# Cached keys turned through DRAM and VectorE blocks instead of on TensorE

## What was changed

- The cached keys no longer pass TensorE. SyncE writes the key half of `kv_raw` to a DRAM scratch and reads it back with four DMAs into `k_blocks`, 32 partitions each, so that a position's 128 values lie as four pieces of 32 on four groups of partitions. VectorE transposes the 32x32 blocks (`v.transpose`) into `k_turned`, from which the splits read.
- The gather is issued three steps ahead instead of two, once the key half has been written to DRAM; the indices of all groups are computed at the start.
- The rope of the new key moves from VectorE to GpSimd, and its norm is split from that of q, which now runs at the start of the next step.
- The last head's probabilities are normalised on ScalarE.
- The splits of the weights are dealt out by chunk: GpSimd and ScalarE take chunks 0 and 3 of `wqkv` and 0 and 1 of `wo`; VectorE makes both parts of the others.
- The order changes on ScalarE (three of the squares of q go behind the split of k) and on VectorE (the reciprocals of heads 1 and 3 come later).
- The adapter rows have four slots of their own.

```diff
@@ SyncE
+            def turn_pages(s):
+                slot = s % 2
+                sp.wait_ge(kv_in[slot], arrived(s))
+                sp.dma_start(k_bounce[slot], kv_raw[:, slot, :, 0:D]).then_inc(k_out[slot], 16)
+                sp.wait_ge(k_out[slot], arrived(s))
+                if s:
+                    sp.wait_ge(kcT_done, s)
+                blocks = k_bounce[slot].rearrange("(u r) t (i a) -> i (r t) u a", u=NPP, a=PSIZE)
+                for i in range(PGRP):
+                    sp.dma_start(k_blocks[i * PSIZE:(i + 1) * PSIZE].rearrange("p (u a) -> p u a", a=PSIZE), blocks[i]).then_inc(k_in, 16)
...
             for b in (EARLY, EARLY + 1):
                 sp.dma_start(xT_b[b], xT[b]).then_inc(xT_in[b], 16)
+            turn_pages(0)
             sp.wait_ge(angles_ready, 1)
...
+            turn_pages(1)
+            turn_pages(2)
             sp.wait_ge(lin_done, B)
             sp.dma_start(wo_raw[:], wo[0]).then_inc(wo_in, 16)
-            for g in range(1, HK):
...
+            for s in range(HK * B - 3):
+                g, b = s // B, s % B
+                if g < HK - 1 and b == 0:
...
+                    sp.dma_start(wqkv_raw[:], wqkv[g + 1]).then_inc(wqkv_in, 16)
+                if g < HK - 1 and b == 2:
...
+                    sp.dma_start(wo_raw[:], wo[g + 1]).then_inc(wo_in, 16)
+                turn_pages(s + 3)
@@ TensorE
-            def transpose_cache(a, b):
-                pe.wait_ge(kv_in[b % 2], gathered(a, b))
-                for t in range(CT):
-                    mm = pe.transpose(ps_r[:, MISC, t * P:(t + 1) * P], kv_raw[:, b % 2, t, 0:D], eye[:])
-                mm.then_inc(kcT_done, 1)
...
                     if project_next:
-                        transpose_cache(s + 1, bn)
                         project_q(bn, g + 1 if bn == 0 else None)
@@ ScalarE
+            def normalise(s, h):
+                act.wait_ge(invsum_ready, s * REP + h + 1)
+                nc.scalar.mul(prob[:, h], prob[:, h], inv_sum[:, h:h + 1]).then_inc(prob_act, 1)
...
                     if project_next:
                         copy_q(s + 1)
-                        square_q(s + 1, bn)
                     exp(s, b, 2)
                     exp(s, b, 3)
-                    if project_next:
+                    normalise(s, 3)
+                    if project_next:
...
                         copy_kv(s + 1, bn)
+                        square_k(s + 1, bn, squares)
+                        square_q(s + 1, bn, (0,), squares)
...
                     split_p(s, 4)
                     if project_next:
                         split_k(s + 1, bn)
+                        square_q(s + 1, bn, (1, 2, 3), squares)
@@ VectorE
+            def transpose_cache(a, b):
+                dve.wait_ge(k_in, PGRP * 16 * (a + 1))
+                if a:
+                    dve.wait_ge(kc_lo, a)
+                v.transpose(k_turned[:].rearrange("p (t u r) -> p u r t", t=CT, u=CT * CT),
+                            k_blocks[:].rearrange("p (u r t) -> p u r t", u=CT * CT, t=CT)).then_inc(kcT_done, 1)
...
                     maximum(s, b, 0)
                     if finish_before:
                         split_o(s - 1)
+                    if project_next:
+                        transpose_cache(s + 1, bn)
                     maximum(s, b, 1)
                     inverse(s, 0)
-                    if b == 1:
-                        split_wo(g, (2, 3))
                     if project_next:
                         cache_lo(s + 1, bn)
-                    inverse(s, 1)
                     maximum(s, b, 2)
                     maximum(s, b, 3)
+                    inverse(s, 1)
                     if project_next:
                         rope_q2(s + 1, bn)
                     inverse(s, 2)
+                    inverse(s, 3)
                     if project_next:
                         rope_q3(s + 1)
-                    inverse(s, 3)
-                    if project_next:
                         split_vnew(s + 1, bn)
-                        rope_k(s + 1, bn)
@@ GpSimd
+                    if s:
+                        rms_q(s, b)
+                    if b == B - 1 and not last:
+                        split_wqkv(g + 1, (1,))
                     if project_next:
                         if not (first and b == 0):
                             pool.wait_ge(pv_done, s * NT)
                         split_v(s + 1, bn)
+                    if gather_next:
+                        if s == 0:
+                            pool.wait_ge(idx_step, HK - 1)
+                        pool.wait_ge(k_out[(s + 1) % 2], arrived(s + 1))
+                        pool.wait_ge(vc_ready, (s + 2) * 2)
+                        gather(s + 3)
                     normalise(s, 0)
+                    if project_next:
+                        rope_q1(s + 1, bn)
                     normalise(s, 1)
-                    if project_next:
-                        rope_q1(s + 1, bn)
                     normalise(s, 2)
-                    normalise(s, 3)
-                    if project_next:
-                        rms_of(s + 1, bn)
+                    if project_next:
+                        rope_k(s + 1, bn)
+                        rms_k(s + 1, bn)
+                    if b == 0:
+                        split_wo(g)
                     if b == B - 2 and not last:
-                        split_wqkv(g + 1)
+                        split_wqkv(g + 1, (0,))
```

More of the change, by code:

```diff
@@ L52 @@
 WARM = 14
+POOL_CHUNKS = (0, 3)
+DVE_CHUNKS = (1, 2)
+HALF_O = REP // 2
 TWO_PI = 2 * np.pi
@@ L94, in cond_resid_kernel @@
         idx_f = sb("idx_f", [P, B])
-        idx = sb("idx", [P, B], I32)
+        idx = sb("idx", [P, HK, B], I32)
+        k_blocks = sb("k_blocks", [P, L])
+        k_turned = sb("k_turned", [P, L])
         table_diff = sb("table_diff", [P, B, CT - 1])
@@ L145, in cond_resid_kernel @@
         b_idx = sb("b_idx", [P, B], I32)
[L146 to L149, removed]
+        NB = 4
+        h_all = sb("h_all", [P, P])
+        b_all = sb("b_all", [P, HID])
+        h_b = [h_all[slot * PSIZE:slot * PSIZE + R + 1] for slot in range(NB)]
+        b_b = [b_all[slot * PSIZE:slot * PSIZE + R + 1] for slot in range(NB)]
         lw, lw_hi, lw_lo = wo_raw, wo_hi, wo_lo
@@ L171, in cond_resid_kernel @@
         key_pos = wo_raw[:, 0]
+        squares_0 = [rot2[:, h * D:(h + 1) * D] for h in range(1 + REP)]
+        squares = [b_all[:, h * D:(h + 1) * D] for h in range(REP)] + [h_all[:]]
+        k_bounce = nc.dram_tensor("k_bounce", (2, P, CT, D), F32).ap()
         kv_quads = kv.rearrange("(r t) n -> r (t n)", t=CT)
@@ L188, in cond_resid_kernel @@
         dve_step = sem("dve_step")
-        ss_biased = sem("ss_biased")
-        idx_step = sem("idx_step")
+        ss_q_biased = sem("ss_q_biased")
+        ss_k_biased = sem("ss_k_biased")
+        k_out = [sem("k_out0"), sem("k_out1")]
+        k_in = sem("k_in")
         angles_ready = sem("angles_ready")
@@ L197, in cond_resid_kernel @@
         kv_idx_ready = sem("kv_idx_ready")
+        idx_step = sem("idx_step")
         pos_permuted = sem("pos_permuted")
@@ L214, in cond_resid_kernel @@
         wqkv_lo_pool = sem("wqkv_lo_pool")
+        wqkv_hi_dve = sem("wqkv_hi_dve")
         wqkv_lo_dve = sem("wqkv_lo_dve")
         wo_hi_ready = sem("wo_hi_ready")
-        wo_lo_ready = sem("wo_lo_ready")
+        wo_lo_pool = sem("wo_lo_pool")
+        wo_hi_dve = sem("wo_hi_dve")
+        wo_lo_dve = sem("wo_lo_dve")
         projq_done = sem("projq_done")
@@ L224, in cond_resid_kernel @@
         vnew_lo = sem("vnew_lo")
-        sq_ready = sem("sq_ready")
-        rs_ready = sem("rs_ready")
+        sq_q_ready = sem("sq_q_ready")
+        sq_k_ready = sem("sq_k_ready")
+        rs_q_ready = sem("rs_q_ready")
+        rs_k_ready = sem("rs_k_ready")
         q_cos = sem("q_cos")
@@ L229, in cond_resid_kernel @@
         qrot_ready = sem("qrot_ready")
+        k_rope_step = sem("k_rope_step")
         k_roped = sem("k_roped")
@@ L247, in cond_resid_kernel @@
         invsum_ready = sem("invsum_ready")
-        prob_ready = sem("prob_ready")
+        prob_pool = sem("prob_pool")
+        prob_act = sem("prob_act")
         pT_done = sem("pT_done")
@@ L264, in over_groups, with arrived @@
                 group(g, g == 0, g == HK - 1)
-        def gathered(a, b):
-            return (a - b) * 8 + (b // 2 + 1) * 16
+        def arrived(s):
+            return 16 * (s // 2 + 1)
         def split3(pe, o, w_hi, w_lo, m_hi, m_lo, first, last):
@@ L351, in lora_out @@
                 pe.wait_ge(h_ready, b + 1)
-                pe.matmul(lin_bank[b], h_b[:, b % 4], b_b[b % NB], start=False, stop=True).then_inc(lin_done, 1)
+                pe.matmul(lin_bank[b], h_b[b % NB], b_b[b % NB], start=False, stop=True).then_inc(lin_done, 1)
             def transpose_x1(b):
@@ L364, in project_q @@
                     if group is not None:
-                        lo_ready = wqkv_lo_pool if k < HALF_K else wqkv_lo_dve
```

(142 more changed lines are left out.)

59 lines of the change are left out of this document (20 added, 39 removed).

## What the kernel has to compute

```
x = x + linear(x) + lora(x, adapter)
q = rope(rmsnorm(x @ Wq.T)); k = rope(rmsnorm(x @ Wk.T)); v = x @ Wv.T
k_all = concat([k_cache[block_table], k]); v_all = concat([v_cache[block_table], v])
scores = q @ k_all.T * SCALE, masked where a cached key is past cache_seqlens
probs = softmax(scores)
x = x + (probs @ v_all) @ Wo.T
```

## The kernel as it stood

| | |
|---|---|
| median of 3 runs | 1176.83 us |
| profiled execution, its time | 1176.42 us |
| profiled execution, its span | 1174.2 us |
| TensorE busy | 1159.9 us (99%) |
| VectorE busy | 929.5 us (79%) |
| ScalarE busy | 758.1 us (65%) |
| GpSimd busy | 698.0 us (59%) |
| granted TensorE clock, mean | 0.994 |
| DMA packets | 16696, 64.17 MB, mean 55 GB/s |

### Its profile

One profiled execution on the slowest core, in us unless ns is written; L12 is line 12 of the kernel. 1 busy time (PEld: TensorE's weight loads), 2 busy tenths in 40 slices (PEclk: granted clock), 3 DMA queues, 4 the chain that ended last, 5 costly groups with the idle time before them and its releaser, 6 DMA issues.

```text
span 1174.2 us, 19768 instructions
## 1 busy us (share of the span) xinstructions
PE 1159.9 (99%) x6892; PEld 1022.2 (87%) x6892; DVE 929.5 (79%) x2308; ACT 758.1 (65%) x2017; POOL 698.0 (59%) x765
## 2 busy tenths in 40 slices
PE   9899999999999999999999999999999999999997
PEld 7578888888888888898888889888888888888886
DVE  7688778877888878887788777888788877887875
ACT  3366657766766667666577567666666666775663
POOL 6656557655665657565575556755575655755651
PEclk9799999999999999999999999999999999999999
DMA  6231112111022001111112110220112111011100
GB/s 204 82 140 59 37 37 82 63 37 37 18 91 72 22 34 63 64 54 37 37 72 73 37 36 20 90 73 18 37 43 71 67 37 37 19 37 55 38 27 27
DMA packets 16696, 64.17 MB, mean 55 GB/s; under 512 B 2131, under 2 KB 2387, under 8 KB 14550
## 3 DMA queue, kind: packets, MB, share of 16 engines
q0 software_dynamic: 9728, 34.08, 9.5%
q1 hardware_dynamic: 6726, 28.58, 6.5%
q10 hardware_dynamic: 144, 0.26, 0.1%
HBM read 60.82 MB, written 2.10 MB: 54 GB/s over the span
## 4 chain that ended last, share of the span: by engine, by line
PE 92%; DVE 3%; DMA 2%; POOL 1%; ACT 1%; issue 1%; SPq 0%; POOLq 0%; DVEq 0%
PE ps_r L272 12%; PE ps_r L273 12%; PE ps_r L274 12%; PE ps_s L418 12%; PE ps_o L272 6%; PE ps_s L272 6%; PE ps_o L274 6%; PE ps_o L273 6%; PE ps_s L274 6%; PE ps_s L273 6%; PE ps_r L380 2%; PE ps_r L387 2%; DMA kv_raw<-xT 1%; DVE prob L816 1%; POOL prob L972 1%; PE ps_r L392 1%
## 5 line engine op out<-in xcount | busy, mean ns | idle before, releaser
L936 POOL TENSOR_SCALAR prob<-prob,inv_sum 128x640 f32<-128x640 f32 x256 | 245.8, 965 | 238.2 <-DVE inv_sum L827 238.2
L816 DVE CUSTOM_DVE_ANT_0 prob<-ps_s,mask 128x640 f32<-128x640 f32 x256 | 209.6, 819 | 169.1 <-PE ps_s L274 169.1
L577 ACT ACTIVATE prob<-prob,neg_max,rs 128x640 f32<-128x640 f32 x256 | 236.5, 924 | 104.4 <-DVE neg_max L822 93.6
L586 ACT ACTIVATE pT_hi<-ps_s 128x512 fp32r<-128x512 f32 x256 | 139.4, 600 | 127.1 <-PE ps_s L418 127.1
L272 PE MATMUL ps_r<-wqkv_hi,x1T_hi 128*128 128x512 f32 (+1 forms) x512 | 179.2, 350 | 0.0
L274 PE MATMUL ps_r<-wqkv_hi,x1T_lo 128*128 128x512 f32 (+1 forms) x512 | 173.6, 339 | 0.0
L273 PE MATMUL ps_r<-wqkv_lo,x1T_hi 128*128 128x512 f32 (+1 forms) x512 | 172.9, 338 | 0.0
L681 DVE TENSOR_TENSOR pT_lo<-ps_s,pT_hi 128x512 fp32r<-128x512 f32 x256 | 164.4, 684 | 7.0 <-ACT pT_hi L586 1.7
L418 PEld LDWEIGHTS ps_s<-eye,prob 128*128 128x128 f32 x1280 | 147.5, 140 | 21.4 <-POOL prob L936 2.8
L418 PE MATMUL ps_s<-eye,prob 128*128 128x128 f32 x1280 | 161.8, 273 | 1.5 <-POOL prob L936 1.1
L272 PE MATMUL ps_s<-kT_hi,qT_hi 128*128 128x320 f32 x512 | 158.3, 309 | 1.1 <-DVE row_max L816 0.6
(11 more groups left out here) (168 smaller groups left out, 2730.3 us busy)
## 6 DMA issues: line engine op xcount, KB each, us to landing
wqkv_raw<-wqkv SPq DMA_DIRECT2D x8, 1536.0 KB, 7.3
wo_raw<-wo SPq DMA_DIRECT2D x8, 1024.0 KB, 4.9
out<-acc SPq DMA_DIRECT2D x8, 256.0 KB, 2.0
wo_raw<-WT SPq DMA_DIRECT2D x4, 256.0 KB, 4.3
acc<-x SPq DMA_DIRECT2D x1, 1024.0 KB, 5.6
kv_raw<-kv,idx POOLq DMA_INDIRECT x64, 4.4
acc<-x SPq DMA_DIRECT2D x4, 256.0 KB, 3.6
acc<-xT SPq DMA_DIRECT2D x3, 256.0 KB, 5.3
```

Source lines behind the costliest of these rows:

```text
L577: nc.scalar.activation(prob[:, h], prob[:, h], ACT.Exp, scale=rs[:, b % 2, h:h + 1], bias=neg_max[:, h:h + 1], accum_out=row_sum[:, h:h + ...
L586: nc.scalar.activation(pT_tiles[t][0], ps_s[:, t % 4], ACT.Copy).then_inc(p_hi, 1)
L816: v.tensor_tensor_reduce(out=prob[:, h].rearrange("p (a n) -> p a n", a=2), in0=ps_s[:, 2 * (h % 2):2 * (h % 2) + 2, 0:NH], in1=mask[:, b] ...
L936: q.tensor_scalar(prob[:, h], prob[:, h], inv_sum[:, h:h + 1], 1.0, ALU.mult, ALU.mult).then_inc(prob_ready, 1)
```

## Forecast, written ahead of the run

TensorE was taken to bound the kernel. From 1176.8 us, 27.5 us of key transposes were subtracted and 2 us added back for start and order, giving 1151 us, with a range of 1142 to 1185 us.

## Measured

New time over old: 1.0101, so slower.

The changed kernel takes 1187.75 us (median of 4 runs, 1186.57 to 1190.3), the kernel before beside it 1176.49 us. The ratio is 1.0101, with a 95% interval of 1.0087 to 1.0115: slower by 1.0%.

A forecast was written before the change was run, and what follows sets the result against it.

The forecast's parts named there:

- TensorE sets the pace: Whole kernel: TensorE busy 1159.9 of 1174.2 us, with 92% of the chain of waits; only what leaves it gains time.
- the key transposes that leave it cost 0.43 us a step: TensorE, each cached key tile: four transposes take 0.35 us of its stream and delay the next start another 0.08 us.
- The term of 27.5 us: TensorE's key transposes: 64 times 0.43 us saved, all of it on the path.
- no new wait of size: Helper engines: added work stays off the path as long as it fits, so no sizeable new wait was expected.
- The last normalisation finishes earlier on ScalarE: Last head's probabilities: on GpSimd the last two normalisations ran 2.15 us, ending at 612.19; ScalarE should finish the last earlier.
- The block transpose takes an estimated 0.7 us on VectorE: VectorE, cached keys: a 128x512 block transpose was put at 0.7 us, like its other passes of that size.
- 1 to 3 us given back: Start and order: 1 to 3 us lost, as the key bounce is queued ahead of other loads.
- The rival, keys that come late through DRAM, at 1550 us: DRAM bounce: 2048 pieces at 0.18 us make 23 us a step, VectorE waits; near 1550 us; any slowdown had chance 0.24.

## Looking back

### Why the prediction was wrong

It said 1151 us, with a range of 1142 to 1185, and the kernel takes 1187.75 us where the kernel before takes 1176.49.

**The main cause.** The change puts weight work into GpSimd's queue where the next step's work stands behind it. Two of the four low parts of wo, all of which VectorE made before, are now GpSimd's and stand ahead of the norm factors of q for the step with b = 1 (b counts the sequences of a group, 0 to 7). Of the two low parts of wqkv that GpSimd made before as well, both at the end of the step with b = 6, the second now stands at the start of the step with b = 7. In these two of eight steps TensorE waits: one with b = 1 lasts 19.8 us in the mean and one with b = 7 18.5 us, where the others last 16.74. That is 24.5 + 12.1 = 36.6 us beyond plain steps, more than the 27.1 us that the change gains.

With the two subtractions for wo moved behind the norm factors of q in GpSimd's queue and nothing else changed, the b = 1 steps took 17.7 us and the kernel 1169.7 us, below the kernel before: 16.4 of the 24.5 us are shown to be a matter of their place. With wo split by ScalarE and VectorE as before, and the subtraction for the last chunk of wqkv left out, the kernel took 1164.2 us, and 12.3 of the 36.6 us stayed. So 24.3 us go with these three subtractions of GpSimd, which is more than what separates the two kernels; for the one of wqkv it is not shown whether its place or its work costs its 8.4 us. The other 12.3 us fall on steps in which VectorE also has weight work among the maxima or ahead of them. In that run TensorE lost 1.05 us of the b = 1 step 33 waiting for the probabilities, and no run separated this further.

**TensorE sets the pace, and the key transposes that leave it cost 0.43 us a step.** Right to the digit: 47 of the 63 distances between step starts are 16.74 to 16.77 us where before all but one of them were 17.17 to 17.18. The term of 27.5 us is there, as 27.1.

**The work that is added to the other engines brings "no new wait of size".** This step failed. It rested on busy time averaged over the whole span, in which GpSimd had 40% free, and on rows of a single step of the kernel before. The prediction named what leaves GpSimd and VectorE (a normalisation, the rope of the key) and said nothing of the weight splits that the diff deals to GpSimd or moves in its queue, although the diff showed both where they were put and that the norm factors of q had moved to the start of the next step, behind them. The two subtractions took 3.52 us, and the factors came 4.5 us into the step with b = 1; in a plain step they were there when it began. The sum had nothing for these waits, and they came to 36.6 us. Of these, 2.7 us are the lower clock that TensorE was granted in two of the steps, just behind its longest waits.

**The last normalisation finishes earlier on ScalarE.** In a plain step it does: it ended 9.8 us into the step, where GpSimd's had ended 11.1 us into the step that the prediction read. In the b = 7 step it could not help: its reciprocal stood behind a rope product of VectorE that took 1.78 us, and TensorE waited for GpSimd's normalisations, which ended later still.

**The block transpose takes an estimated 0.7 us on VectorE.** It took 1.10 us, and did not show in a plain step. With wo split by ScalarE and VectorE as before, VectorE also had two subtractions for wo between its maxima; there that stretch was too full, and steps b = 1 took 17.8 us.

**1 to 3 us given back, for the start, where the way of the keys through DRAM is queued ahead of other loads, and for order.** The start grew by 2.3 us and the end shrank by 1.2, so the size is right. The reason given was not checked; the longest wait of TensorE in the start grew from 2.66 to 5.85 us, and it waits for VectorE there, not for a load: just ahead of it VectorE's two subtractions of wqkv took 7.59 us, in the kernel before 5.34, and the two copies that the change adds another 1.02.

**The rival, keys that come late through DRAM, at 1550 us.** It did not happen. The packets of SyncE's queue rose from 6726 to 175688 and their time from 6.5% of 16 x 1174.2 us to 21.8% of 16 x 1184.8 us, so an added packet took about 2911 / 168962 us = 17 ns, a tenth of the 0.18 us a piece that the rival reckoned with. The reads landed in 4.2 us, some 10 us ahead of their use. The kernel became slower in another way than the one priced.

### What to carry to other kernels

When one engine is at 99% and the change frees some of it, the gain holds only as far as every helper's queue lets it: look for work that comes once in several steps (weight splits, index updates) and follow, for that step, what stands behind it in the same queue until something the pacing engine needs. A table of step starts, sorted by the kind of step, shows at once that a loss of 10 us is a gain of 27 us and a loss of 37 in 15 of the 63 distances, which no average shows. And put the short operation that others wait for (here the norm factors, 1.3 us) ahead of the long one that has time.

### What the hardware showed

VectorE and GpSimd lengthened each other's subtractions of wo, which read SBUF alone. The groups of VectorE and of GpSimd in the changed kernel, from 200 to 1150 us:

```profile
L718 DVE TENSOR_TENSOR wo_lo<-wo_raw,wo_hi 128x512 fp32r<-128x512 f32 x14 | 16.7, 1232 | 0.0
...
L1015 POOL TENSOR_TENSOR wo_lo<-wo_raw,wo_hi 128x512 fp32r<-128x512 f32 x14 | 24.6, 1776 | 21.4 <-ACT wo_hi L551 21.4
```

and the same two with GpSimd's subtractions moved behind the norm factors, where those of VectorE had all but ended when GpSimd's began:

```profile
L718 DVE TENSOR_TENSOR wo_lo<-wo_raw,wo_hi 128x512 fp32r<-128x512 f32 x14 | 9.0, 678 | 0.0
...
L1015 POOL TENSOR_TENSOR wo_lo<-wo_raw,wo_hi 128x512 fp32r<-128x512 f32 x14 | 19.2, 1390 | 0.0
```

Side by side the same operations took 1232 and 1776 ns, one after the other 678 and 1390 ns. So about 0.8 us of the 3.52 us that delayed the norm factors was this, and the rest the subtractions themselves. In the step with b = 7 VectorE's rope product started at 615.29 us, while GpSimd was normalising, and ended at 617.07, 0.3 us after GpSimd's own product; in the next step, with GpSimd's product already over, it took 0.40 us. The Trainium skill says in "SBUF — State Buffer", section "Who interferes with whom": "A DVE instruction with two SBUF inputs contends with a GpSimd instruction that reads SBUF". The numbers above agree with it. By that rule the change has a side effect: the low part of the keys read PSUM before (682 ns in the mean) and now reads `k_turned` in SBUF as its second SBUF input. With wo split by ScalarE and VectorE as before it stood beside GpSimd's work in every step b = 1 and took 1.21 us in all eight; in the changed kernel its mean stayed at 677 ns.

TensorE's granted clock fell behind long waits. In each step b = 1 of the changed kernel TensorE stood idle for 0.53 to 0.67 us and soon after for 1.33 to 1.35 us. In two of the eight the granted clock was then 0.50, the lower of its two levels (1.2 of 2.4 GHz), for 3.4 us, and the step lasted 20.8 us instead of 19.4 to 19.5. With the last low part of wqkv left out and wo as in the changed kernel, three of the eight lasted 20.8 us, again with the clock at 0.50 behind the same two waits. In the three kernels with wo moved or split as before, where no wait of TensorE was longer than 0.85 us from the second step up to the last, the granted clock was 1.00 from 63 to 1138 us. Why it fell in some of the eight steps and not in others, no run shows.
